# Keys' weights ahead of the second tile's rows, values staged apart, third tile's statistics moved, last residual rows in buffers of their own

### What does this kernel compute?

```python
xn = layernorm(x)
# attention: 16 heads of 64, scaled by sigmoid(unity_scale) / 8
allowed = (j % 4 == 0) | (abs(i - j) <= 8)
attn = softmax(where(allowed, q @ k.T, -inf)) @ v
attn_out = attn @ o_w + o_b
# feed part: token mix with the token before
xr = mu_r * xn + (1 - mu_r) * xn_prev
xk = mu_k * xn + (1 - mu_k) * xn_prev
ffn_out = sigmoid(xr @ W_r.T) * (relu(xk @ W_k.T) ** 2 @ W_v.T)
out = x + attn_out + ffn_out
```

### Which lines change?

The load of the keys' weights is issued after the third block of rows has landed instead of the sixth; rows 4 and 5 are loaded after its first half, rows 6 and 7 after its second. The values of tile 1 are staged in a part of the buffer of input rows instead of in the buffers of tile 0's values; rows 8 and 9, which use that part, wait for the values' stores. The half swaps of the first tiles' keys are issued during tile 2. Statistics, normalization and mixes of tiles 1 and 2 are put in another order on VectorE, ScalarE and TensorE. The last two residual rows are loaded into a part of the values' weights, and the wait for the last gate stands one batch later; the load of the output's weights is issued after the last residual store.

```diff
@@ -148,6 +148,7 @@
         return ps[:, b * 512:(b + 1) * 512]
 
 
+    x3_ld = [sem(f"x3_ld{i}") for i in range(2)]
     xe_ld = [sem(f"xe_ld{i}") for i in range(4)]
     ones_late, mu_ld = sem("ones_late"), sem("mu_ld")
     c_ld, us_ld, ob_ld = sem("c_ld"), sem("us_ld"), sem("ob_ld")
@@ -223,6 +224,12 @@
 
         return xnT1 if t == 1 else xnT
 
+    def values_out(t, f):
+
+        if f == 0:
+            return vs[:, t * 1040:(t + 1) * 1040]
+        return B[:, (f - 1) * 1040:f * 1040] if t == 1 else vst[f - 1]
+
     def keys_out(t):
 
         return xr[:, 0:3072] if t == 1 else ktcst
@@ -301,50 +308,67 @@
 
         return 16 if n < 8 else 16 * ((n - 8) // 3 + 2)
 
+    def x_again(r):
+
+        return wv[:, (r - 30) * 2048:(r - 29) * 2048].bitcast(F32) if r >= 4 * NT - 2 else x2[r % 2]
+
+    def x_again_loaded(r):
+        return (x3_ld[r % 2] if r >= 4 * NT - 2 else x2_ld[r % 2]), 16
+
     def sync_program(sp):
         sp.dma_start(out=ident[:], in_=ident_h).then_inc(c_ld, 16)
         for n in range(8):
+            if n in (4, 6):
+                sp.wait_ge(wk_ld[(n - 4) // 2], 16)
             sp.dma_start(out=x_buffer(n), in_=x[n * 128:(n + 1) * 128, :]).then_inc(*x_loaded(n))
             if n == 3:
                 sp.dma_start(out=mu_sb[:], in_=mu).then_inc(mu_ld, 16)
                 sp.dma_start(out=tiny[:, 0:1], in_=us).then_inc(us_ld, 16)
 
         def load_x(n):
+            if n in (8, 9):
+                for i in range(3):
+                    sp.wait_ge(v_st[i], 32)
             sp.wait_ge(xn_done, n - 7 if n < 11 else n - 2)
             sp.dma_start(out=x_buffer(n), in_=x[n * 128:(n + 1) * 128, :]).then_inc(*x_loaded(n))
 
         def load_again(r):
             if r == 0:
                 sp.wait_ge(xn_done, 4)
-            if r >= 2:
+            if r >= 4 * NT - 2:
+                sp.wait_ge(v_ps, 4 * NT)
+            elif r >= 2:
                 sp.wait_ge(y_st[r % 2], 16 * (r // 2))
-            sp.dma_start(out=x2[r % 2], in_=x[r * 128:(r + 1) * 128, :]).then_inc(x2_ld[r % 2], 16)
+            sp.dma_start(out=x_again(r), in_=x[r * 128:(r + 1) * 128, :]).then_inc(*x_again_loaded(r))
 
         def store_transposed(t):
             sp.wait_ge(xT_evac, 4 * (t + 1))
             sp.dma_start(out=xnT_scr[t], in_=rows_T(t)).then_inc(xT_st, 16)
 
-        def store_keys(t):
-            sp.wait_ge(k_evac, 8 * (t + 1))
-            sp.dma_start(out=ktc_scr[:, :, t * 384:(t + 1) * 384],
-                         in_=keys_out(t).rearrange("p (i w) -> p i w", i=8)).then_inc(k_st, 16)
+        def swap_keys(t):
+
             lower, upper = slice(0, 64), slice(64, 128)
             to, of = (lower, upper) if t % 2 == 0 else (upper, lower)
             sp.dma_start(out=ktw[to, :].rearrange("p (i w) -> p i w", i=8)[:, :, t // 2 * 128: t // 2 * 128 + 128],
                          in_=kts[of, :].rearrange("p (i w) -> p i w", i=8)[:, :, t * 128: t * 128 + 128]
                          ).then_inc(kw_ld, 16)
 
+        def store_keys(t):
+            sp.wait_ge(k_evac, 8 * (t + 1))
+            sp.dma_start(out=ktc_scr[:, :, t * 384:(t + 1) * 384],
+                         in_=keys_out(t).rearrange("p (i w) -> p i w", i=8)).then_inc(k_st, 16)
+
         def store_values(t):
             for f in range(1, 4):
                 sp.wait_ge(v_evac, 4 * t + f + 1)
-                sp.dma_start(out=v_rows[t, f - 1], in_=vst[f - 1]).then_inc(v_st[f - 1], 16)
+                sp.dma_start(out=v_rows[t, f - 1], in_=values_out(t, f)).then_inc(v_st[f - 1], 16)
 
         store_transposed(0)
         store_transposed(1)
         store_keys(0)
-        sp.dma_start(out=obrep[:], in_=o_b).then_inc(ob_ld, 16)
         store_keys(1)
         store_values(0)
+        sp.dma_start(out=obrep[:], in_=o_b).then_inc(ob_ld, 16)
         load_again(0)
         load_again(1)
         store_values(1)
@@ -366,6 +390,8 @@
             load_again(4 * t + 1)
             store_keys(t)
             store_values(t)
+            for k in range(t + 1) if t == 2 else (t,):
+                swap_keys(k)
             if t + 1 < NT:
                 load_again(4 * t + 2)
                 load_again(4 * t + 3)
@@ -386,6 +412,8 @@
         sp.wait_ge(v_ps, 4 * NT)
         sp.wait_ge(xT_st, 16 * NT)
         sp.dma_start(out=xnq[:], in_=xnT_scr[0]).then_inc(xq_ld, 16)
+        load_again(4 * NT - 2)
+        load_again(4 * NT - 1)
         sp.wait_ge(k_st, 16 * NT)
         sp.dma_start(out=masks[:], in_=masks_h).then_inc(mask_ld, 16)
         for i in range(3):
@@ -409,8 +437,6 @@
         swap_queries(1)
         sp.wait_ge(fill_ps, 8)
         sp.dma_start(out=xnq[:], in_=xnT_scr[1]).then_inc(xq_ld, 16)
-        load_again(4 * NT - 2)
-        load_again(4 * NT - 1)
         sp.wait_ge(y_done, 8 * NT)
         sp.wait_ge(gate_done, 8 * NT)
         for i in range(2):
@@ -460,7 +486,7 @@
                 sp.dma_start(out=xnq[:], in_=xnT_scr[t + 2]).then_inc(xq_ld, 16)
 
     def gpsimd_program(gp):
-        gp.wait_ge(*x_loaded(5))
+        gp.wait_ge(*x_loaded(2))
         for half in range(2):
             w = slice(512 * half, 512 * half + 512)
             gp.dma_start(out=wk.rearrange("p (i m) -> p i m", i=8)[:, :, w],
@@ -469,6 +495,8 @@
             if i == 3:
                 gp.memset(vs[:, 0:4160].rearrange("p (k w) -> p k w", w=65)[:, :, 64:65], 1.0)
                 gp.memset(B[:, 31872:34992].rearrange("p (k w) -> p k w", w=65)[:, :, 64:65], 1.0)
+                gp.wait_ge(xn_done, 4)
+                gp.memset(B[:, 0:3120].rearrange("p (k w) -> p k w", w=65)[:, :, 64:65], 1.0)
                 gp.memset(onesf[:], 1.0).then_inc(ones_set, 1)
                 gp.wait_ge(xn_done, 8)
             gp.dma_start(out=dst.rearrange("p (i m) -> p i m", i=8),
@@ -476,12 +504,15 @@
         gp.wait_ge(ob_ld, 16)
 
         def add_bias(r):
-            gp.wait_ge(x2_ld[r % 2], 16 * (r // 2 + 1) + (16 if r % 2 == 0 else 0))
-            gp.tensor_tensor(x2[r % 2], x2[r % 2], obrep[:], ALU.add).then_inc(ob_added, 1)
+            if r >= 4 * NT - 2:
+                gp.wait_ge(*x_again_loaded(r))
+            else:
+                gp.wait_ge(x2_ld[r % 2], 16 * (r // 2 + 1) + (16 if r % 2 == 0 else 0))
+            gp.tensor_tensor(x_again(r), x_again(r), obrep[:], ALU.add).then_inc(ob_added, 1)
 
         def store_y(r):
             gp.wait_ge(y_done, 2 * (r + 1))
-            gp.dma_start(out=y_scr[r * 128:(r + 1) * 128, :], in_=x2[r % 2]).then_inc(y_st[r % 2], 16)
+            gp.dma_start(out=y_scr[r * 128:(r + 1) * 128, :], in_=x_again(r)).then_inc(y_st[r % 2], 16)
 
         for t in range(NT):
             if t == 2:
@@ -502,15 +533,21 @@
                           0.0).then_inc(edge_set, 1)
             add_bias(4 * t)
             add_bias(4 * t + 1)
+            if t == NT - 1:
+                add_bias(4 * t + 2)
+                add_bias(4 * t + 3)
             store_y(4 * t)
-            add_bias(4 * t + 2)
+            if t < NT - 1:
+                add_bias(4 * t + 2)
             store_y(4 * t + 1)
-            add_bias(4 * t + 3)
+            if t < NT - 1:
+                add_bias(4 * t + 3)
             store_y(4 * t + 2)
             store_y(4 * t + 3)
 
         gp.wait_ge(v_ps, 4 * NT)
-        gp.wait_ge(s_ps, 1)
+        for i in range(2):
+            gp.wait_ge(y_st[i], 16 * 2 * NT)
         gp.dma_start(out=wo.rearrange("p (i m) -> p i m", i=8),
                      in_=o_w.rearrange("(i p) m -> p i m", p=128)).then_inc(wo_ld, 16)
 
@@ -523,8 +560,7 @@
             r = 4 * t + f
             gp.dma_start(out=y_buffer(t, f), in_=y_scr[r * 128:(r + 1) * 128, :]).then_inc(y_loaded(t, f)[0], 16)
 
-        for i in range(2):
-            gp.wait_ge(y_st[i], 16 * 2 * NT)
+        gp.wait_ge(s_ps, 1)
         load_rows(0, 0)
         load_rows(0, 1)
         for t in range(NT):
@@ -636,12 +672,12 @@
                 v.scalar_tensor_tensor(xk[:, c], difference(t, i), mum1[:, 8 + i:9 + i], rows_T(t)[:, c],
                                        ALU.mult, ALU.add).then_inc(xk_done, 1)
 
-        def mix_receptance(t):
+        def mix_receptance(t, part=range(8)):
             if t == 0:
                 v.wait_ge(k_st, 32)
             else:
                 v.wait_ge(fv_ps, 8 * t)
-            for i in range(8):
+            for i in part:
                 c = slice(i * 512, (i + 1) * 512)
                 v.scalar_tensor_tensor(xr[:, c], difference(t, i), mum1[:, i:i + 1], rows_T(t)[:, c],
                                        ALU.mult, ALU.add).then_inc(xr_done, 1)
@@ -655,7 +691,7 @@
             r = 4 * t + f
             for half in range(2):
                 n = 8 * t + 2 * f + half
-                xh = x2[r % 2][:, half * 512:(half + 1) * 512]
+                xh = x_again(r)[:, half * 512:(half + 1) * 512]
                 v.wait_ge(sig_done, n + 1)
                 v.wait_ge(fv_ps, n + 1)
                 v.tensor_mul(sig[n % 2], sig[n % 2],
@@ -685,28 +721,28 @@
             square(0, m)
```

(46 more changed lines are left out.)

### What did one profiled run look like?

How to read it: one execution, slowest core, us unless ns; L and a number is a source line. 1 busy time by engine, 2 the same in 40 slices (tenths; PEclk the granted TensorE clock), 3 DMA queues, 4 the chain that set the end, 5 groups by cost and what they waited for, 6 DMA issues and landing times.

```text
span 1359.4 us, 21363 instructions; the slowest of 8 cores (1350.5 to 1359.4 us)
## 1 busy us (share of the span) xinstructions
PE 1251.8 (92%) x6920; PEld 537.0 (40%) x6920; DVE 694.2 (51%) x1045; ACT 750.0 (55%) x948; POOL 140.5 (10%) x146
## 2 busy tenths in 40 slices
PE   1978989999999999998988999999999999998896
PEld 1433444444444444444333333333333333333332
DVE  5405758383837474533444555455554554544452
ACT  1413224242434343322788787887877877888860
POOL 1001311121212030211000000000100000000000
PEclk9998989999999999999999999999999999999997
DMA  9994334251616161583722264442534336334142
GB/s 204 179 186 138 124 107 161 78 190 48 212 45 216 47 216 39 155 208 109 169 70 61 78 179 105 125 122 78 173 110 124 110 87 176 102 100 135 48 127 93
DMA packets 86040, 171.12 MB, mean 126 GB/s; under 512 B 15808, under 2 KB 42432, under 8 KB 83888
## 3 DMA queue, kind: packets, MB, share of 16 engines
q1 hardware_dynamic: 63792, 104.75, 27.1%
q0 software_dynamic: 22144, 65.02, 17.7%
HBM read 119.85 MB, written 55.13 MB: 129 GB/s over the span
## 4 chain that ended last, share of the span: by engine, by line
PE 83%; DMA 5%; DVE 4%; issue 3%; SPq 2%; ACT 1%; POOL 1%; DVEq 0%; POOLq 0%; ACTq 0%
PE ps L943 36%; PE ps L1108 16%; PE ps L1060 9%; PE ps L1057 8%; PE ps L1093 5%; PE ps L1090 5%; PE ps L1120 2%; DMA v_scr<-B 1%; SPq L333 1%; PE ps L1083 1%; DMA W<-k_w 1%; ACT W L922 1%; DMA B<-x 1%; DMA y_scr<-B 1%; PE ps L933 1%
## 5 line engine op out<-in xcount | busy, mean ns | idle before, releaser
L922 ACT ACTIVATE W<-ps 128x1024 bf16<-128x1024 f32 x512 | 488.8, 1026 | 92.0 <-PE ps L1091 46.2
L943 PE MATMUL ps<-W,B 128*128 128x512 bf16 x1472 | 323.5, 381 | 6.6 <-DVE B L652 4.7
L1108 PE MATMUL ps<-W,vs 128*65 128x512 bf16 x1024 | 281.3, 382 | 17.8 <-DVE obrep L752 13.1
L943 PE MATMUL ps<-B,W 128*128 128x512 bf16 x1024 | 228.8, 383 | 26.7 <-ACT B L854 13.7
L943 PEld LDWEIGHTS ps<-W,B 128*128 128x128 bf16 x1472 | 144.0, 98 | 180.8 <-issue 11.7
L943 PEld LDWEIGHTS ps<-B,W 128*128 128x128 bf16 x1024 | 100.3, 99 | 147.1 <-issue 31.7
L1108 PEld LDWEIGHTS ps<-W,vs 128*65 128x65 bf16 x1024 | 102.2, 112 | 107.3 <-issue 45.8
L1060 PE MATMUL ps<-W 128*128 128x512 bf16 x512 | 132.6, 388 | 0.2
L871 ACT ACTIVATE B<-ps 128x512 f32<-128x512 f32 x64 | 38.2, 597 | 170.1 <-PE ps L943 164.3
L1057 PE MATMUL ps<-B,W 128*128 128x512 bf16 x448 | 116.1, 382 | 3.5 <-DVE B L661 3.5
L677 DVE TENSOR_TENSOR B<-ps,B 128x512 f32<-128x512 f32 x64 | 44.2, 691 | 137.0 <-PE ps L1060 133.1
(11 more groups left out here) (89 smaller groups left out, 1083.3 us busy)
## 6 DMA issues: line engine op xcount, KB each, us to landing
B<-x SPq DMA_DIRECT2D x60, 512.0 KB, 5.2
y_scr<-B POOLq DMA_DIRECT2D x32, 512.0 KB, 3.0
B<-y_scr POOLq DMA_DIRECT2D x32, 512.0 KB, 4.4
out<-B POOLq DMA_DIRECT2D x32, 512.0 KB, 3.3
B<-rec_scr SPq DMA_DIRECT2D x30, 512.0 KB, 8.0
B<-xnT_scr SPq DMA_DIRECT2D x8, 1024.0 KB, 12.0
xnT_scr<-B SPq DMA_DIRECT2D x7, 1024.0 KB, 10.3
B<-v_scr SPq DMA_DIRECT2D x30, 219.4 KB
```

The lines of the kernel that those rows point to most:

```text
L922: a.activation(pbuf[place(p, k)], src, AF.Exp).then_inc(e_done, 1)
L943: inst = pe.matmul(bank(group_bank(t, j)), weights(i), moving(i), start=(i == 0), stop=(i == 7))
L1108: inst = pe.matmul(bank(6)[0:65, :], vs[:, w:w + 65], moving, start=(g + i == 0), stop=(g + i == 7))
```

### What were the times without the change?

| | before |
|---|---|
| median of 3 runs | 1360.78 us (1359.03 to 1361.88) |
| the profiled execution | 1360.94 us, span of its slowest core 1359.4 us |
| spans of the 8 cores | 1350.5 to 1359.4 us |
| granted TensorE clock of the cores | 0.981 to 0.990 |
| TensorE busy | 1251.8 us (92%) |
| VectorE, ScalarE, GpSimd busy | 694.2, 750.0, 140.5 us |
| keys of tile 0 begin | 32.31 us |
| keys of tile 1 begin | 51.43 us |
| feed keys of tile 0 begin | 106.77 us |
| feed values of tile 0 begin | 122.32 us |
| first attention scores | 640.38 us |
| transfer engines busy, 8 to 107 us | 90% or more, one slice of 2.75 us excepted |

### Did it help?

New time over old: 0.9921, so faster.

The changed kernel took 1351.69 us (median of 5 runs) beside 1360.78; over the undisturbed executions the ratio is 0.9921, 95% interval 0.9898 to 0.9945, a gain of about 11 us where 24 were forecast. (Two of the five, 1513.62 and 1554.57 us, had the cores of a die at a lower granted clock and are left out of every ratio here.) Timed again beside other executions of the kernel before, the ratio was 0.9903 (0.9882 to 0.9923).

A forecast was written before the change was run, and what follows sets the result against it. TensorE, busy 92% of the span, was taken to set the end, so its idle waits counted. Gains of 17 + 5 + 3 = 25 us, less about 1 for new ScalarE waits, gave 1337 us, range 1328 to 1348.

The forecast's parts named there:

- 17 at the start: First two tiles: earlier second tile's keys (about 6 us) and values' own buffer (13.7), together 20; about 17 us kept.
- 5 in the second tile: Second tile: statistics out of the way, mix between squares; of 6.6 us waits some 2 stay, gain 5 us.
- 3 at the change of stages: Change of stages: last rows there early, gate waited for later; exponent's table load and first exponent set pace; gain 2.5 to 3.
- less 1: Inside the gates: new waits of ScalarE on statistics cost about 1 us.
- the second tile's keys should begin near 45 us instead of 51.4, a gain of about 6: Start: keys' weights come earlier, rows 4 to 7 after them, TensorE waits for those rows; still about 6 us gained.
- Theory that the key stores bound it instead: Tile 0's receptance mix waits for key stores landing late whatever TensorE does; an earlier second tile brings nothing; no chance given.
- the forecast's bound: Tile 0's feed values, begun at 122.3 us before, hardly start before 104 to 106: engines full, last feed weights landed at 104.

### Why was the prediction wrong?

The forecast was 1337 us, a gain of 24, as the sum of 17 at the start, 5 in the second tile and 3 at the change of stages, less 1. The measured gain is 11 us: ratio 0.9921 (0.9898 to 0.9945), and 13 us, 0.9903, when timed again.

**Main cause of the gain: the wait for the eviction of values is gone.** TensorE waited 13.4 us there on the median core and does not now. With the values staged as before and all else changed, the wait was 4.0 us and the ratio 0.9948 against 0.9903 on the same chip: the buffer is worth about 6 us by the slowest core and 4 by the median core. The rest of that wait is gone without the buffer: it ended near 103 us instead of 107.6, and TensorE came to it 4.5 us later. The earlier end goes with SyncE's order (a half swap's issue had held the value stores for 18.14 us), which is read from the traces and was not isolated.

**Main cause of the shortfall, and the step that failed: "the second tile's keys should begin near 45 us instead of 51.4, a gain of about 6".** They began at 58.3 us on the median core against 52.3, a loss of 6 (the second tile is tile 1, and its rows are blocks 4 to 7). With the old start put back alone they began at 51.1, and the third tile at 187.2 us instead of 191.0; the median core took 3.7 us less. So the new start cost time where it was to bring some. (The slowest core alone, with 0.9888 against 0.9903, does not settle it.) The feed values of tile 0, which the forecast had 17 us earlier, came 10.5 us earlier on the median core (12.2 when profiled again) and 15.7 with the old start: the start is most of the shortfall. The weights did come earlier, though they were asked for 4.6 us earlier and not 6: the first keys began at 23.9 us on the median core (forecast 21), and the wait fell from 12.9 to 4.2 us on the slowest. But TensorE needs the weights and then the rows, and moving rows behind weights moved the wait from one to the other: 13.65 us for block 4 on the slowest core. The forecast knew that rows 4 to 7 come after the weights; it took their landing alone as the wait. It left out that engines wait in program order: VectorE had block 6's statistics, which landed at 44.12 us, ahead of block 4's normalization, while block 4 had landed at 34.35. With blocks 4 and 5 normalized first the wait fell from 13.3 to 5.4 us on the median core and tile 1's keys came 2 to 4 us sooner; then ScalarE's evictions, behind block 7's deviation, held TensorE for 4.1 us on the median core. TensorE's own order, with the transposes of blocks 4 and 5 ahead of four groups of keys that need no new rows, was not tried apart.

That the transfer engines were full was right as far as it went (before, 90% or more up to 104.5 us, one slice excepted, and 68% in the slice behind). While the weights and rows share them, a block of 512 KB took 10.0 us from the issue at 24.38 to 34.35 us. The Trainium skill (DMA: Bandwidth & Descriptors, section on queues, rings and completion order) says that each transfer engine goes round between the queues that have work, packet by packet; the trace agrees, in that block 4, asked for 11 us after the weights' second half, lands within 1 us of it (the chain of waits has that half end at 33.8 us).

The wait also lowered TensorE's clock. These are stretches of the slowest core of the changed kernel (stretch, length, TensorE busy, granted clock, transfer engines' share, GB/s):

```profile
33.00:46.00 13.00, 0.10 (x1) 0.69 1.04 230
46.00:52.00 6.00, 5.24 (x26) 0.53 1.08 216
52.00:58.00 6.00, 5.96 (x40) 1.00 1.00 126
```

After 13.65 us of idleness the clock granted from 46 to 52 us is 0.53, nearly the lower level of 1.2 GHz, and full only from 52. Two blocks' transposes and the 32 products behind them took 1.87 and 8.65 us there, against 1.06 and 7.07 with the start put back: 2.4 us more. Before, the wait for values cost the same way (0.72 from 107 to 113 us; 64 products took 15.72 us there against 13.98), so removing one such wait and making another gave nothing back here: the clock over the first 250 us is 0.95 to 0.97 in both kernels. With the start put back it was 0.99 on nearly every core. The wait ahead of the first keys costs too, though the row of the granted clock does not show it: it reads 1.00 behind that wait before, changed and with the start put back, but the first 32 products took 9.92 us with the start put back (15.05 us of waiting) and 8.66 in the changed kernel (4.21 us), against 7.07 at full pace; of the 9.92, six products from 37.6 us took 2.67, twice the time of later ones. Why the row does not show it stays open.

**Theory that the key stores bound it instead.** The forecast said that feed values could hardly start before 104 to 106 us because of the transfers; they started at 113.6 on the median core (124.1 before), set by TensorE's own course: 58.3 us and four stages of 13.8. Where TensorE came earlier, with the old start, the forecast's bound did show: two cores waited 4.0 and 4.7 us for the last feed weights and began at 106.1 and 108.5 us. Freeing the mix of the key stores took away TensorE's wait of 1.5 us (0.5 when profiled again) and no time (0.9913, 0.9897 to 0.9928), and together with the new order it gave no more than that order alone (0.9895 and 0.9903).

**Second tile: forecast 5, measured 5.3 us** (from tile 1's feed keys to tile 2's keys: 54.2 us before, 48.9 after; 50.6 when profiled again, 3.6). The wait left was said to be 2 us and was 5.2 on the slowest core. The last squares and mixes were slowed by GpSimd's bias adds, as the last section shows.

**Change of stages: forecast 3, measured 0.5 us** on the median core (from the first pair of score products to the next, 3.5 us before and 2.9 after). The size was read from one core: the 3.54 us was that of the slowest core in that execution, where most cores waited 0.7 to 1.4.

**From the median core to the metric.** The three terms on the median core (the first taken at tile 1's feed keys) are 8.7, 5.3 and 0.5, together 14.5, and its span fell by 14.8 us in the two profiled executions, the slowest core's by 10.2. Part of the 14.8 belongs to the execution profiled before, a long one: over the undisturbed executions timed side by side the median core fell by 11.7 us and the whole time by 13.2. So the terms together are too large by some 3 us, which cannot be placed in one of them, and a loss between the median core and the slowest is not shown.

### What carries over to other kernels?

When a load is moved ahead of another, follow each engine's program from the delayed data on: the first instruction that waits for a late block holds all that stands behind it, also work on blocks that have landed. A wait that ends at a store can be shortened by what stands in the same queue ahead of it as well as by another buffer; here the buffer was worth 4 to 6 us, and the other part was seen in the traces only. And size a term on the median of the cores, since a wait of the slowest core can be its own, and compare the profiled execution with the others, since it can be a long one.

### What did the runs show of the hardware?

VectorE was held up beside GpSimd. On the slowest core of the changed kernel VectorE's squares (L688) and mixes (L682) of tile 1, from 152 to 166 us, take 0.42 and 0.75 us, save two:

```profile
160.00 1.85 DVE L688 TENSOR_TENSOR B<-B 128x512 bf16<-128x512 bf16 x1 [0.64 <-ACT B L898]
161.77 0.74 DVE L682 SCALAR_TENSOR_TENSOR B<-kts,mum,vs 128x512 bf16<-128x512 bf16 x1
162.43 0.41 DVE L688 TENSOR_TENSOR B<-B 128x512 bf16<-128x512 bf16 x1
162.77 2.82 DVE L682 SCALAR_TENSOR_TENSOR B<-kts,mum,vs 128x512 bf16<-128x512 bf16 x1
```

and GpSimd's bias adds run beside just these:

```profile
159.19 2.38 POOL L511 TENSOR_TENSOR B<-B,obrep 128x1024 f32<-128x1024 f32 x1 [6.58 <-DMA B<-x]
162.71 2.34 POOL L511 TENSOR_TENSOR B<-B,obrep 128x1024 f32<-128x1024 f32 x1 [1.14 <-DMA B<-x]
```

Each slow instruction of VectorE starts within an add and ends 0.3 to 0.5 us after it; the two lost 1.4 and 2.1 us, together 3.5 of TensorE's 5.2 us wait, though no run took the adds away. The adds were not slowed (2.38 and 2.34 us, the median of 30 is 2.37). In the squares of tile 0 the slowest one took 1.96 to 2.59 us on each of the eight cores. The Trainium skill (SBUF — State Buffer, section on who interferes with whom) states that a VectorE instruction with two inputs in SBUF contends with a GpSimd instruction that reads SBUF, and that the order of issue decides which of them blocks; the trace agrees, for a tensor_tensor and a scalar_tensor_tensor that both start after the add.

The issue of one transfer can hold its queue for long: the half swap between partitions of SBUF (128 KB, issued behind a key store of 768 KB) held SyncE's queue for 17.1 to 19.8 us on the eight cores before, and the first value store behind it for 7.2 to 9.3, where value stores without a swap ahead took 0.33 us each.
